# Experts' loop reordered, and a token's two experts sorted by number over two passes: 76 units in place of 78

## The diff under test

A token's two choices are no longer ordered by their logits but by the experts' numbers: the lower number goes to pass 0, the higher to pass 1. Pass 0 then can't have expert 7, and pass 1 not expert 0, so that each has seven lists, and the fixed number of units falls from 39 to 38 in each pass. The gate gets a few operations for it (minimum and maximum of the two, which leads, and both one-hot rows at once). In the loop over units the work of each engine is put in another order: GpSimd gathers for unit u+5 before it scatters unit u, TensorE turns the rows of u+2 ahead of the first layer of u+1, ScalarE and VectorE follow; `xn` gets two buffers, and `y` gives way to the half of the row buffer that is not in use.

```diff
-PASS_UNITS = (B * T + E * (UNIT - 1)) // UNIT
+FIRST = E - 1
+PASS_UNITS = (B * T + FIRST * (UNIT - 1)) // UNIT
...
                 if m >= 0:
-                    gate_hot(m, 1).then_inc(hot_made, 1)
+                    after_gate()
+                    for i, (pick, lead) in enumerate(((ALU.max, ALU.is_ge), (ALU.min, ALU.is_lt))):
+                        tt(out=lower[:, :, i], in0=top[:, 0, :], in1=top[:, 1, :], op=pick)
+                        last = tt(out=leads[:, :, i], in0=top[:, 0, :], in1=top[:, 1, :], op=lead)
+                    next_gate(last)
...
+                    after_gate()
+                    tt(out=hot[:, m % 2, :, :, :],
+                       in0=rank[:, :].unsqueeze(1).unsqueeze(1).broadcast_to([P, TILES, TOP, E]),
+                       in1=lower[:, :, :].unsqueeze(3).broadcast_to([P, TILES, TOP, E]), op=ALU.is_equal
+                       ).then_inc(hot_made, 1)
                     dve.wait_ge(ratio_made, m + 1)
+                    next_gate(tt(out=leads[:, :, :], in0=leads[:, :, :],
+                                 in1=ratio[:, :].unsqueeze(2).broadcast_to([P, TILES, TOP]), op=ALU.max))
...
-        xn = sb("xn5", [P, PAIR, C])
-        y = sb("y", [P, PAIR, C])
+        xn = sb("xn5", [P, 2, PAIR, C])
...
             for u in range(UNIT_COUNT):
-                scatter(u)
                 ahead = u + ROWBUFS - 1
                 if ahead < PASS_UNITS or PASS_UNITS + EARLY_ROWS <= ahead < UNIT_COUNT:
                     gather(ahead)
                 elif ahead < UNIT_COUNT:
                     gather_first_half(ahead)
+                scatter(u)
                 if u == PASS_UNITS - 1:
...
                 if u + 2 < UNIT_COUNT:
+                    high_rows(u + 2)
+                if u + 3 < UNIT_COUNT:
+                    normalise(u + 3)
+                if u + 2 < UNIT_COUNT:
                     copy_high(u + 2, es[u % 2 + 2])
+                    copy_low(u + 2, es[u % 2 + 2])
                 if u + 1 < UNIT_COUNT:
                     high_hidden(u + 1, 0)
-                if u + 2 < UNIT_COUNT:
-                    high_rows(u + 2)
-                    copy_low(u + 2, es[u % 2 + 2])
-                if u + 1 < UNIT_COUNT:
                     high_hidden(u + 1, 1)
-                if u + 3 < UNIT_COUNT:
-                    normalise(u + 3)
...
+            def spare_half(u):
+                return slice(C, 2 * C) if u < PASS_UNITS else slice(0, C)
+
             def add_second_bias(u, e):
                 dve.wait_ge(y_summed, u + 1)
-                if u:
-                    dve.wait_ge(z_made, PAIR * u)
-                nc.vector.tensor_tensor(out=y[:, :, :], in0=ps_y[u % 2][:, :].rearrange("p (t c) -> p t c", t=PAIR),
+                nc.vector.tensor_tensor(out=rows[:, u % ROWBUFS, :, spare_half(u)],
+                                        in0=ps_y[u % 2][:, :].rearrange("p (t c) -> p t c", t=PAIR),
...
                 if u:
-                    finish(u - 1, before)
+                    add_second_bias(u - 1, before)
                 before = es[u % 2]
+                if u + 2 < UNIT_COUNT:
+                    low_rows(u + 2)
+                if u:
+                    finish_rows(u - 1)
                 if u + 1 < UNIT_COUNT:
                     add_bias(u + 1, es[u % 2 + 1], 0)
                     add_bias(u + 1, es[u % 2 + 1], 1)
                     low_hidden(u + 1, 0)
-                if u + 2 < UNIT_COUNT:
-                    low_rows(u + 2)
-                if u + 1 < UNIT_COUNT:
                     low_hidden(u + 1, 1)
...
+                if u + 2 < UNIT_COUNT:
+                    turn_rows(u + 2)
                 if u + 1 < UNIT_COUNT:
                     first_layer(u + 1)
-                if u + 2 < UNIT_COUNT:
-                    turn_rows(u + 2)
                 second_layer(u, es[u % 2])
```

More of the change, by code:

```diff
@@ L1078, in mix @@
         rest = sb("rest4", [P, TILES, E])
-        top = sb("top", [P, TILES])
+        top = sb("top", [P, TOP, TILES])
+        lower = sb("lower", [P, TILES, TOP])
+        leads = sb("leads", [P, TILES, TOP])
+        first_hot = sb("first_hot", [P, TILES, E], BF16)
         hot = sb("hot", [P, 2, TILES, TOP, E], BF16)
@@ L1310, in gate_rank, with gate_top @@
                              in1=rank[:, :].unsqueeze(1).broadcast_to(by_token), op=ALU.mult))
-            def gate_top():
+            def gate_top(i):
                 after_gate()
[L1314 to L1319, removed]
+                next_gate(reduce(top[:, i, :], score[:, :, :], AX.X, ALU.max))
             for n in range(NB + 2):
@@ L1359, in _ @@
                 if m >= 0:
-                    gate_top()
+                    gate_top(0)
                 if normal:
@@ L1365, in _ @@
                 if m >= 0:
-                    if m >= 2:
-                        dve.wait_ge(counted, m - 1)
-                    next_gate(gate_hot(m, 0))
+                    after_gate()
+                    next_gate(tt(out=first_hot[:, :, :], in0=score[:, :, :],
+                                 in1=top[:, 0, :].unsqueeze(2).broadcast_to(by_token), op=ALU.is_equal))
                 if normal:
@@ L1372, in _ @@
                     after_gate()
-                    instruction = stt(out=rest[:, :, :], in0=hot[:, m % 2, :, 0, :], scalar=NEG, in1=logits,
+                    instruction = stt(out=rest[:, :, :], in0=first_hot[:, :, :], scalar=NEG, in1=logits,
                                       op0=ALU.mult, op1=ALU.add)
@@ L1392, in _ @@
                 if m >= 0:
-                    gate_top()
+                    gate_top(1)
                 if normal:
@@ L1400, in _ @@
                 if m >= 0:
+                    if m >= 2:
+                        dve.wait_ge(counted, m - 1)
+                    after_gate()
+                    tt(out=hot[:, m % 2, :, :, :],
+                       in0=rank[:, :].unsqueeze(1).unsqueeze(1).broadcast_to([P, TILES, TOP, E]),
+                       in1=lower[:, :, :].unsqueeze(3).broadcast_to([P, TILES, TOP, E]), op=ALU.is_equal
+                       ).then_inc(hot_made, 1)
                     dve.wait_ge(ratio_made, m + 1)
+                    next_gate(tt(out=leads[:, :, :], in0=leads[:, :, :],
+                                 in1=ratio[:, :].unsqueeze(2).broadcast_to([P, TILES, TOP]), op=ALU.max))
                     next_gate(ts(whole[:, :], ratio[:, :], 1.0, None, ALU.add))
@@ L1412, in _ @@
                     tokens = slice(m * TILES, (m + 1) * TILES)
-                    nc.vector.tensor_copy(entry[:, tokens, 0, 1].bitcast(F32), share[:, :])
-                    tt(out=entry[:, tokens, 1, 1].bitcast(F32), in0=ratio[:, :], in1=share[:, :],
+                    tt(out=entry[:, tokens, :, 1].bitcast(F32), in0=leads[:, :, :],
+                       in1=share[:, :].unsqueeze(2).broadcast_to([P, TILES, TOP]),
                        op=ALU.mult).then_inc(entries_made, 1)
@@ L1539, in units_by_expert @@
         at = i * PASS_UNITS
-        nc.vector.tensor_copy(clipped[:, at:at + E], numbers[:, 0:E])
+        nc.vector.tensor_copy(clipped[:, at:at + FIRST], numbers[:, i:i + FIRST])
         for e in range(E):
@@ L1556, in units_by_expert @@
     for i in range(TOP):
-        here = slice(i * PASS_UNITS + E, (i + 1) * PASS_UNITS)
+        here = slice(i * PASS_UNITS + FIRST, (i + 1) * PASS_UNITS)
         steps.done(tt(out=passed[:, :, :], in0=number.unsqueeze(2).broadcast_to(table),
@@ L1581 @@
 LAGGING = 2
-MORE = PASS_UNITS - E
+MORE = PASS_UNITS - FIRST
 def rows_landed(u):
@@ L1663, in load @@
                     sp.wait_ge(scattered[(u - LISTS) % ROWBUFS], EACH * ((u - LISTS) // ROWBUFS + 1))
-                if u == E:
+                if u == FIRST:
                     sp.wait_ge(table_made, 1)
                 i, k = u // PASS_UNITS, u % PASS_UNITS
-                row = ((i * E + k) * REGION if k < E else
+                row = ((i * E + i + k) * REGION if k < FIRST else
                        sp.value_load(row_of[0:1, u:u + 1], min_val=0, max_val=LIST_ROWS - UNIT))
@@ L1754, in normalise @@
                 act.wait_ge(gathered[u % ROWBUFS], rows_landed(u))
-                if u:
-                    act.wait_ge(x_turned, u)
+                if u >= 2:
+                    act.wait_ge(x_turned, u - 1)
                 for t in range(PAIR):
-                    last = nc.scalar.activation(xn[:, t, :], rows[:, u % ROWBUFS, t, 0:C], ACT.Identity,
+                    last = nc.scalar.activation(xn[:, u % 2, t, :], rows[:, u % ROWBUFS, t, 0:C], ACT.Identity,
                                                 scale=lists[:, u % LISTS, t, 2:3].bitcast(F32),
@@ L1782, in _ @@
             normalise(0)
+            normalise(1)
             high_rows(0)
-            normalise(1)
             high_rows(1)
+            normalise(2)
             copy_high(1, es[1])
+            copy_low(1, es[1])
             high_hidden(0, 0)
             high_hidden(0, 1)
-            copy_low(1, es[1])
-            normalise(2)
```

(31 more changed lines are left out.)

## The computation

```python
xf = x.reshape(-1, H)                          # 8192 tokens after layernorm
logits = xf @ Wr + br                          # 8 experts
topk_w, topk_idx = jax.lax.top_k(logits, 2)
topk_w = softmax(topk_w)
gate = sum(one_hot(topk_idx, 8) * topk_w[..., None], axis=1)
h = relu(einsum('th,ehf->etf', xf, W1) + b1[:, None, :])   # 256 -> 512
y = einsum('etf,efh->eth', h, W2) + b2[:, None, :]         # 512 -> 256
out = x + einsum('te,eth->th', gate, y)
```

## The kernel as it stood

| what | value |
|---|---|
| median of 3 runs | 2661.37 us |
| lowest, highest | 2653.38, 2670.4 us |
| the profiled execution: time, span | 2672.93 us, 2671.1 us |
| busy over the span: PE | 2363.3 us (88%) |
| DVE | 2053.5 us (77%) |
| ACT | 1736.1 us (65%) |
| POOL | 903.7 us (34%) |
| DMA moved | 256.70 MB |

### Its profile

One profiled execution on the slowest core, in us unless ns is written; L12 is line 12 of the kernel. 1 busy time (PEld: TensorE's weight loads), 2 busy tenths in 40 slices (PEclk: granted clock), 3 DMA queues, 4 the chain that ended last, 5 costly groups with the idle time before them and its releaser, 6 DMA issues. The chain is left out here.

```text
span 2671.1 us, 47837 instructions
## 1 busy us (share of the span) xinstructions
PE 2363.3 (88%) x16491; PEld 1386.6 (52%) x16491; DVE 2053.5 (77%) x4914; ACT 1736.1 (65%) x2837; POOL 903.7 (34%) x1153
## 2 busy tenths in 40 slices
PE   6886699998999999999899999998879459998998
PEld 6774333333333333343333333333256259998998
DVE  3876888988988799988889898984058537776776
ACT  3663177766767677767767777767845247776775
POOL 1443021221121112112112112112127757777785
PEclk8997599999999899989999999999989779999999
DMA  3777824234145044143243243201079323333442
GB/s 144 257 260 226 115 41 76 49 63 108 34 59 88 28 63 76 42 63 58 60 63 60 58 63 61 57 9 31 20 253 290 115 65 127 117 111 102 128 124 81
DMA packets 150177, 256.70 MB, mean 96 GB/s; under 512 B 74847, under 2 KB 93953, under 8 KB 141748
## 3 DMA queue, kind: packets, MB, share of 16 engines
q1 hardware_dynamic: 115168, 162.88, 27.5%
q0 software_dynamic: 31680, 83.41, 9.8%
q10 hardware_dynamic: 3092, 7.36, 1.7%
HBM read 148.35 MB, written 110.53 MB: 97 GB/s over the span
## 5 line engine op out<-in xcount | busy, mean ns | idle before, releaser
L865 ACT ACTIVATE prob<-ps_s 128x512 f32<-128x512 f32 (+5 forms) x1620 | 1078.6, 714 | 481.7 <-PE ps_s L963 479.2
L888 DVE TENSOR_REDUCE maxes<-ps_m 128x2 f32<-128x1024 f32 x768 | 914.2, 1222 | 134.7 <-PE ps_m L1004 131.6
L963 PE MATMUL ps_s<-q_st,k_st 50*128 50x512 f32 (+3 forms) x2560 | 611.3, 413 | 77.2 <-ACT prob L865 56.3
L1004 PE MATMUL ps_m<-k_st,q_st 48*128 48x512 f32 (+3 forms) x2560 | 613.8, 449 | 74.2 <-DVE maxes L888 39.6
L814 POOL TENSOR_SCALAR_AFFINE_SELECT prob<-prob 128x256 f32<-128x256 f32 x512 | 203.6, 407 | 1360.7 <-ACT prob L865 1229.4
L984 PE MATMUL ps_o<-prob,v_sb 128*17 128x512 f32 (+3 forms) x5120 | 618.4, 557 | 1.4 <-ACT prob L865 0.7
L1004 PEld LDWEIGHTS ps_m<-k_st,q_st 48*128 48x128 f32 x2560 | 279.4, 195 | 542.1 <-DVE maxes L888 265.0
L892 DVE CUSTOM_DVE_ANT_0 junk<-ps_m,causal 128x128 f32<-128x128 f32 (+3 forms) x1024 | 453.1, 484 | 45.5 <-PE ps_m L1004 43.6
L963 PEld LDWEIGHTS ps_s<-q_st,k_st 50*128 50x128 f32 x2560 | 321.3, 191 | 299.4 <-ACT prob L865 221.7
L94 PE MATMUL ps_hidden<-x_hi,first_lo 128*128 128x256 f32 x624 | 178.4, 286 | 5.1 <-ACT first_lo L1750 3.6
L94 PE MATMUL ps_out<-experts_hi,h_lo 128*128 (+1 forms) x624 | 182.4, 292 | 0.0
(11 more groups left out here) (188 smaller groups left out, 3282.9 us busy)
## 6 DMA issues: line engine op xcount, KB each, us to landing
parts_dram<-parts SPq DMA_DIRECT2D x64, 512.0 KB, 3.8
q_st<-parts_dram SPq DMA_DIRECT2D x84, 256.0 KB, 8.8
k_st<-parts_dram SPq DMA_DIRECT2D x84, 256.0 KB, 17.9
v_dram<-v_out SPq DMA_DIRECT2D x16, 544.0 KB, 5.5
xin<-in_L_attn_x SPq DMA_DIRECT2D x16, 512.0 KB, 6.0
ffn_raw<-in_L_ffn_W POOLq DMA_DIRECT2D x32, 256.0 KB, 5.2
y_dram<-y_sb SPq DMA_DIRECT2D x64, 128.0 KB, 2.1
split_hi<-ffn_hi POOLq DMA_DIRECT2D x16, 512.0 KB, 3.2
```

Source lines behind the costliest of these rows:

```text
L865: last_exp = nc.scalar.activation(prob[:, at:at + n, lo:TB], bank[:, 0:n, lo:TB], ACT.Exp, scale=DH ** -0.5)
L888: return nc.vector.tensor_reduce(maxes[:, 2 * pair:2 * pair + 2, qt, kc], bank[:, :, :], AX.X, ALU.max)
L963: mm = nc.tensor.matmul(ps_s[k % 2][:, i, lo:TB], k_st[half(h % 2, ROWS), w % BUFS, h // 2, kt * P:(kt + 1) * P], q_st[half(h % 2, ROWS), ...
L1004: mm = nc.tensor.matmul(ps_m[slot][:, i, 0:wide], q_st[half(i, STACK), w % BUFS, pair, qt * P:(qt + 1) * P], k_st[half(i, STACK), w % BUFS ...
```

## Timing with the edit

Slower: a run takes 3.5% more time than it did.

The changed kernel takes 2760.37 us (median of 10 runs, 2748.58 to 2766.26), the kernel before 2664.09 us beside it (10 runs). The ratio is 1.0354 with a 95% interval of 1.0323 to 1.0385: 96 us slower.

The account below looks back on a forecast made before the run. GpSimd, waiting for each scatter's landing, was to replace TensorE as the limit: 70 rounds at 7.9 in place of 6.10 us, +126 us, less 12.2 us for two units, +114 us, gives 2775 us, range 2710 to 2825 us.

Parts of the forecast that it names:

- The size of the wait: GpSimd's loop over units: the gather stands until the previous scatter lands, an estimated 2.8 us after its issue ends.
- the rest: Small VectorE operations added to the gate, the longer start and 54 matmuls missing around the pass boundary: small beside +114 us.
- that term: Loop over units: some 70 rounds at 7.9 us in place of TensorE's 6.10 us, +126 us.
- The pass boundary: Between the passes: 341 - 287 = 54 matmuls missing before the change, worth 6 us, taken as small.
- the strongest way to the other side: Loop over units: scatter lands almost at once, TensorE stays the limit, 12 and 6 us saved: 2643 us; no separate chance.
- all else is small: Outside the landing wait and two units saved: gate operations, longer start and boundary matmuls, small beside +114 us.

## Afterwards

### Why the prediction was right, and where its reasons fell short

**The direction, the size and the mechanism held.** The prediction said that the gather moved ahead of the scatter must wait for the landing of the scatter issued just before it, that GpSimd thereby replaces TensorE as the limit, and that this gives 2775 us; 2760 us was measured. In the changed kernel's trace the first gather of a round stands idle for 2.52 us in pass 0 until that scatter has landed, where GpSimd had gaps of 0.30 us before, and the rounds of pass 0 take 7.70 us in the mean against 6.17 us. From 2200 to 2400 us GpSimd waited 62.4 us for these landings and 0.3 us for VectorE, and the chain that ended last runs through its issues and the landing of `out`. Moving this gather alone, in a kernel otherwise as before with all its 78 units, gave 2768.41 us against 2661.79 us: ratio 1.0423 (1.0377 to 1.0468). That is the main cause of the measured time: a wait for a DMA's landing inside the round of the engine that was already nearly full. It is enough for the whole loss, but not the only thing in the change that is, as said below.

**The size of the wait.** The prediction took 2.8 us after the end of the issue; GpSimd's idle time was 2.5 us for scatters of 2 KB rows and 2.2 us for those of 1 KB rows. That the figure came so near was in part luck: the issue at 2438.83 us, from which it was read, had stood idle for 0.30 us only, its ordinary gap, so the row bounds the landing from above and doesn't measure it. The Trainium skill, "DMA: Bandwidth & Descriptors", section "Anatomy of one DMA — SWDGE (gpsimd) path", gives a fixed 2.0 us and the bytes at 436 GB/s on top; for 128 rows of 2 KB and of 1 KB that is an estimate of 2.6 and 2.3 us. This trace agrees within 0.3 us: its medians from issue to landing are 2.8 and 2.6 us, the idle times after the issue 2.5 and 2.2 us.

**The sum.** Predicted were 70 rounds at 7.9 us in place of 6.10 us, +126 us, less 12 us for two units, and nothing for the rest. The starts of GpSimd's scatters in the two profiled executions split the difference of their spans, 92 us:

| stretch | before | after |
|---|---|---|
| pass 0, first unit's scatter to the last's | 2181.59 to 2415.88 us, 38 rounds of 6.17 us | 2176.82 to 2461.56 us, 37 rounds of 7.70 us |
| pass boundary | 19.0 us | 29.0 us |
| pass 1, first unit's scatter to the last's | 2434.89 to 2663.35 us, 38 rounds of 6.01 us | 2490.58 to 2756.18 us, 37 rounds of 7.18 us |

The longer rounds cost 37 x (7.70 - 6.17) + 37 x (7.18 - 6.01) = 100 us, so that term was 26 us too high. The two rounds less give back 6.17 + 6.01 = 12.2 us, as predicted; with the sorting alone, and no reordering, the kernel took 2653.27 us against 2663.55 us, ratio 0.9965 (0.9935 to 0.9994), and its two passes 12.8 us less. The pass boundary, called small, cost 10 us more than before (the prediction read 54 matmuls missing there before, from one stretch of 40 us; with the stretch ahead of it they are about 103). The start and the end were 5 us shorter. So two errors partly cancelled: rounds priced too high, and a boundary left out.

**What failed: "the strongest way to the other side", and with it the claim that all else is small.** The prediction held that if the scatter landed almost at once TensorE would stay the limit, at 2643 us. With GpSimd's order alone put back (but for one round at the pass boundary) the kernel took 2762.27 us, no less than with the whole change. The new order of the other engines closes a loop of its own: ScalarE normalises unit u+3 ahead of the hidden activations of u+1, and VectorE makes the low rows of u+3 ahead of weighting the result of u, so that the scatter of u comes behind the gather of u+3, which that kernel issues just after the scatter of u-2. The trace of that run shows the loop closed: scatter, gather, landing, normalise, two weight copies, activations, low rows, weighted result, in 14.43 us for two units, 7.2 us a unit. With the normalising moved back to the end of ScalarE's round the same kernel took 2713.93 us, so that about half of that loss went with it. What is left goes, by the trace of that run, with a shorter loop: TensorE turns rows ahead of its first layer, ScalarE's copy of the next low weights waits for that layer, hidden activations and normalising follow, and the next turning waits for them, 6.78 us a unit against TensorE's 6.10 us. No run changed this loop alone, so its share is read and not tested.

**Why the two losses don't add.** By the order of the code, moving the gather ahead puts it behind the scatter of u-3 in place of u-2, so the long loop then spans three units; that it binds no more is seen in the changed kernel, where no scatter from 2200 to 2400 us waits for VectorE's result. What it pays for this is the landing in each round. Each of the two orders costs about 100 us where it stands alone, and the two together no more than one. With the gather put between the halves of the scatter both waits were seen in one round, at about 1.0 and 1.3 to 1.5 us, and the kernel took 2712.23 us.

### What to carry to other kernels

In a ring of buffers, look at which instruction of the same queue stands directly ahead of a refill: if it is the store from that very buffer, the engine pays a full landing (here 2.2 to 2.5 us) in each round, and one other issue between them hides a part of it. Before putting a loss down to one reordered engine, trace the dependency around the whole ring, count how many units it spans, and divide its length by that number; when one engine's order is changed back and the time doesn't move, as here, look for another loop of about the same length. And time the parts of a combined change one by one: here the sorting was a gain of 9 us (2 to 17) that the reordering hid.

### What the runs showed of the hardware that was not expected

GpSimd's issue of an indirect DMA has no fixed length. Groups of instructions from 2200 to 2400 us, in the kernel after (instruction, count, busy us and mean ns, idle before):

```profile
L1703 POOL DMA_INDIRECT rows<-rows_dram,lists x52 | 55.3, 1064 | 76.1 <-DMA pairs_dram<-rows,lists 62.4 <-issue 13.4 <-DVE rows L1860 0.3
L1728 POOL DMA_INDIRECT pairs_dram<-rows,lists x52 | 52.9, 1017 | 15.8 <-issue 15.8
```

In the kernel before, the same stretch has means of 1283 and 1113 ns. So a part of the wait was given back by shorter issues: the idle time grew by 2.2 us a round and the round by 1.5 us. VectorE was busy some 31 of 40 us before and some 23 to 25 after, but its busy time alone doesn't set the length of an issue: with GpSimd's order put back and the normalising moved back too, it was busy 28 of 40 us and the means were 989 and 1014 ns. What makes an issue long or short the runs don't show.
